# Attention on one core: rotary halves swapped by a permutation matmul, and a new order of the preparation steps

**Trace summary.** The page is one execution under the profiler, slowest core; times in us unless marked ns, Lnnn a source line. Parts: engine busy times, 40 slices in busy tenths (PEclk is TensorE's granted clock), DMA queues, the critical chain, the costliest instruction groups (busy, mean ns, idle before and its releaser), DMA issues.

```text
span 3494.8 us, 41018 instructions
## 1 busy us (share of the span) xinstructions
PE 2872.3 (82%) x13910; PEld 1723.8 (49%) x13910; DVE 2193.0 (63%) x3951; ACT 1543.3 (44%) x2263; POOL 1256.7 (36%) x737
## 2 busy tenths in 40 slices
PE   7767887788663788888973899986899886999999
PEld 3344454445441355555543466653444443666666
DVE  0698899889972655555545222214677776777776
ACT  2667666766641244444440111125877774111111
POOL 0999999999971111111104211101121110001000
PEclk9999999999766899999995899998999988999999
DMA  3111111111105344444624000010000001000000
GB/s 103 37 34 34 40 37 37 34 40 37 37 22 94 50 67 67 70 70 70 83 76 120 26 22 25 25 48 13 7 13 7 7 1 55 7 7 7 13 7 13
DMA packets 102923, 136.14 MB, mean 39 GB/s; under 512 B 13792, under 2 KB 76000, under 8 KB 101568
## 3 DMA queue, kind: packets, MB, share of 16 engines
q1 hardware_dynamic: 97360, 124.70, 16.5%
q0 software_dynamic: 5360, 8.82, 0.9%
HBM read 107.58 MB, written 25.91 MB: 38 GB/s over the span
## 4 chain that ended last, share of the span: by engine, by line
PE 57%; DVE 12%; issue 12%; POOL 8%; ACT 8%; DMA 2%; SPq 1%; DVEq 0%; ACTq 0%; POOLq 0%
PE PS L1327 7%; PE PS L2100 6%; PE PS L2118 6%; POOL Z L699 4%; PE PS L1347 3%; PE PS L1688 3%; PE PS L887 3%; POOL Z L710 3%; DVE Z L649 3%; PE PS L1737 2%; PE PS L955 2%; ACT Z L1841 2%; PE PS L912 2%; PE PS L437 2%; PE PS L469 2%
## 5 line engine op out<-in xcount | busy, mean ns | idle before, releaser
L699 POOL TENSOR_TENSOR Z<-Z 128x1024 f32<-128x1024 f32 x256 | 600.0, 2367 | 11.0 <-PE PS L469 10.9
L649 DVE TENSOR_TENSOR_SCAN Z<-PS,Z 128x1024 f32<-128x1024 f32 x256 | 583.9, 2281 | 13.6 <-ACT PS L581 13.5
L469 PE MATMUL PS<-Z 128*128 128x128 f32 x2048 | 318.1, 302 | 156.9 <-DVE Z L662 135.6
L469 PEld LDWEIGHTS PS<-Z 128*128 128x128 f32 x2048 | 258.0, 155 | 309.2 <-DVE Z L649 140.0
L581 ACT ACTIVATE PS<-Z 128x511 f32<-128x511 f32 x512 | 331.7, 682 | 91.8 <-DVE Z L649 90.9
L1039 ACT ACTIVATE Z<-PS 128x512 f32<-128x512 f32 x320 | 188.4, 594 | 327.2 <-PE PS L937 326.0
L1119 DVE TENSOR_REDUCE Z<-PS 128x1 f32<-128x512 f32 (+2 forms) x384 | 183.3, 508 | 204.4 <-PE PS L913 200.0
L2100 PE MATMUL PS<-Z 128*128 128x512 f32 x576 | 273.8, 600 | 17.5 <-DVE Z L2233 17.5
L710 POOL TENSOR_TENSOR Z<-Z 128x1024 f32<-128x1024 f32 x120 | 283.6, 2363 | 4.2 <-ACT Z L596 4.1
L437 PE MATMUL PS<-Z 128*128 128x512 f32 x512 | 253.5, 612 | 35.0 <-ACT Z L516 34.2
L2151 ACT ACTIVATE Z<-PS 128x512 f32<-128x512 f32 x144 | 85.9, 596 | 416.9 <-PE PS L2100 416.9
(11 more groups left out here) (268 smaller groups left out, 5047.2 us busy)
## 6 DMA issues: line engine op xcount, KB each, us to landing
Z<-rows_b SPq DMA_DIRECT2D x128, 256.0 KB, 3.1
Z<-scr SPq DMA_DIRECT2D x256, 128.0 KB, 7.8
scr<-Z SPq DMA_DIRECT2D x32, 384.0 KB, 2.9
Z<-in_L_ffn_expert_wv SPq DMA_DIRECT2D x4, 2048.0 KB, 17.1
rows_y<-Z SPq DMA_DIRECT2D x35, 128.0 KB, 1.7
Z<-in_L_attn_x SPq DMA_DIRECT2D x8, 512.0 KB, 8.8
Z<-in_L_ffn_expert_proj SPq DMA_DIRECT2D x4, 1024.0 KB, 14.8
rows_n<-Z SPq DMA_DIRECT2D x8, 512.0 KB, 14.6
```

The source lines that it names most:

```text
L469: ins = e.transpose(o[:, c * 128:(c + 1) * 128], self.h(k, c // 2)[:, c % 2, i * 128:(i + 1) * 128], ident)
L649: e.tensor_tensor_scan(h, a, h, 0.0, ALU.mult, ALU.add).then_inc(s["scan"], 1)
L699: e.tensor_tensor(self.h(k, f), self.du[b % 2][:, 2 * f:2 * f + 2, :], b3(self.Bs[k % 2], 1, [128, 2, 512]), ALU.mult).then_inc(s["hin"], 1)
```

**Starting point.**

| | before |
|---|---|
| time, median of 3 (range) | 3498.87 us (3493.47 to 3516.31) |
| profiled execution: its time; its span | 3496.64 us; 3494.8 us |
| mean granted clock of TensorE | 0.909 |
| PE / PEld busy | 2872.3 us (82%) / 1723.8 us (49%) |
| DVE / ACT / POOL busy | 2193.0 us (63%) / 1543.3 us (44%) / 1256.7 us (36%) |
| PE matmuls, weight loads | 13910, 13910 |

**Reference program.**

```python
def _attn(x, ln_w, ln_b, conv_w, attn_w, proj_w, n_head):      # n_head = 16, D = 16, T = 512, C = 256
    h = _layernorm(x, ln_w, ln_b)
    hc = conv_over_time(h, conv_w)                              # depthwise, 3 taps, causal
    q, k, v = jnp.split(hc @ attn_w, 3, axis=-1)                # each to (B, T, 16, 16)
    q = q * cos + _rotate_half(q) * sin                         # _rotate_half: [-x2, x1] of the halves of D
    k = k * cos + _rotate_half(k) * sin
    scores = where(causal, q @ k.T / sqrt(D), -1e30)
    y = softmax(scores) @ v
    return y.reshape(B, T, C) @ proj_w
x = x + _attn(x, ...)
```

**Modification.** The projection onto q and k with the halves of each head exchanged is gone, with its 512 columns of weights. In its place the projected tile is multiplied by a sine table whose halves are exchanged, and a matmul with a 128 x 128 permutation (`swap`) exchanges the halves of the product; VectorE then adds it to the cosine product out of PSUM, an addition that GpSimd did before from SBUF. The numbered pieces become named steps with a slot each. For batch x the steps lie between slot -12 and slot 34 of batch x - 1: the two layernorms in the last slots of the batch before that one, the transposes, the convolution in slots -3 and -2, a head group every six slots from 0 to 25, the values in 32 to 34. Batch 0 gets the same list, with its slots ahead of the first quad, and batch 1's layernorm, transposes and convolution also come before slot 0. The first stack is loaded at slot -26, behind the second head group of batch 0, and the second one at slot 10; before, both came after the whole preparation of batch 0.

```diff
-    PIECES = 44
+    PREP = (
+        (-12, ("stats",)), (-11, ("rstd",)), (-10, ("norm",)), (-9, ("stats2",)), (-8, ("rstd2",)), (-6, ("norm2",)),
+        (-5, ("flip",)), (-4, ("flipped",)), (-3, ("taps", 0)), (-2, ("taps", 1)), (0, ("heads", 0)),
+        (1, ("turned", 0)), (2, ("swap", 0)), (3, ("swapped", 0)), (4, ("high", 0)), (5, ("rest", 0)),
+        (6, ("middle", 0), ("heads", 1)), (7, ("low", 0), ("turned", 1)), (8, ("swap", 1)), (9, ("swapped", 1)),
...
+        (22, ("high", 3)), (23, ("rest", 3)), (24, ("middle", 3)), (25, ("low", 3)), (32, ("values", 0)),
+        (33, ("valued", 0), ("values", 1)), (34, ("valued", 1)))
+    EARLY = -26
...
-        self.wq = ar.take([2, 1280])
+        self.wq = ar.take([2, 768])
+        self.swap = ar.take([128])
...
-        out = [("prep", 0, p) for p in range(P)] + [("load", 0), ("load", 1)]
-        for q in range(N + L + 2):
-            b, at = divmod(q, 4)
-            if q % 2 and (q + 1) // 2 >= 2:
+        out = []
+        for n in range(self.PREP[0][0] - 40, 10 * (N + L + 2)):
+            q, u = divmod(n, 10)
+            if n == self.EARLY:
+                out.append(("load", 0))
+            if q % 2 and u == 0 and q > 0:
                 out.append(("load", (q + 1) // 2))
...
-                if b + 1 < NB:
-                    lo, hi = (min(41, -(-41 * (10 * at + i) // 29)) for i in (u, u + 1))
-                    out.extend(("prep", b + 1, p) for p in range(lo, hi))
-                    if at == 3 and u in (5, 7, 9):
-                        out.append(("prep", b + 1, 41 + (u - 5) // 2))
+            for x in range(NB):
+                out += [(what, x, *rest) for at, *steps in self.PREP if at == n - 40 * (x - 1) for what, *rest in steps]
...
 # TensorE
-            elif 9 <= p < 41 and (p - 9) % 8 < 2:
-                j4, j = (p - 9) // 8, (p - 9) % 8
-                e.wait_ge(s["hc"], b + 2)
-                o = bank(2 + 2 * j4 + j)
-                col = ((j4 // 2) + 2 * (j4 % 2) + 4 * j) * 128
-                for k in range(2):
-                    ins = e.matmul(o, self.wq[:, k, col:col + 128], self.hc[:, k, :], start=k == 0, stop=k == 1)
-                ins.then_inc(s["prod"], 1)
+        def heads(b, j4):
+            e.wait_ge(s["hc"], b + 2)
+            o = bank(b, 2 + 2 * j4)
+            col = ((j4 // 2) + 2 * (j4 % 2)) * 128
+            for k in range(2):
+                ins = e.matmul(o, self.wq[:, k, col:col + 128], self.hc[:, k, :], start=k == 0, stop=k == 1)
+            ins.then_inc(s["prod"], 1)
+        def swap(b, j4):
+            e.wait_ge(*ring.done(self.USES * b + 2 + 2 * j4))
+            e.matmul(bank(b, 3 + 2 * j4), self.swap, self.t1[:, 1, :], start=True, stop=True).then_inc(s["prod"], 1)
...
 # VectorE
-            elif 9 <= p < 41 and (p - 9) % 8 == 2:
...
-                if g:
-                    e.wait_ge(s["radd"], g)
-                for j in range(2):
-                    r = self.USES * b + 2 + 2 * j4 + j
-                    e.wait_ge(s["prod"], r + 1)
-                    e.tensor_tensor(self.t1[:, j, :], ring.buf(r), self.cs[:, 2 * (j4 % 2) + j, :],
-                                    ALU.mult).then_inc(*ring.over(r))
+        def turned(b, j4):
+            r = self.USES * b + 2 + 2 * j4
+            if r > 2:
+                e.wait_ge(*ring.done(r - 1))
+            e.wait_ge(s["prod"], r + 1)
+            for j in (1, 0):
+                ins = e.tensor_tensor(self.t1[:, j, :], ring.buf(r), self.cs[:, 2 * (j4 % 2) + j, :], ALU.mult)
+            ins.then_inc(*ring.over(r))
+        def swapped(b, j4):
+            g, r = 4 * b + j4, self.USES * b + 3 + 2 * j4
+            e.wait_ge(s["prod"], r + 1)
+            e.wait_ge(*ring.done(r - 1))
+            if g >= 2:
+                e.wait_ge(s["p3"], g - 1)
+            e.tensor_tensor(self.kr[g % 2], self.t1[:, 0, :], ring.buf(r), ALU.add).then_inc(*ring.over(r))
...
 # GpSimd
-            if at == 3:
-                e.wait_ge(*ring.done(self.USES * b + 2 + 2 * j4))
-                e.wait_ge(*ring.done(self.USES * b + 3 + 2 * j4))
-                e.tensor_tensor(r, t1[:, 0, :], t1[:, 1, :], ALU.add).then_inc(s["radd"], 1)
...
 # constants
-    sin = np.concatenate([-sin[:8], sin[8:]], axis=0)
+    sin = np.concatenate([sin[8:], -sin[:8]], axis=0)
+            "swap": np.ascontiguousarray(eye[p ^ 8]),
-    arrays["wqkv"] = np.ascontiguousarray(np.concatenate([qk, swapped, w[:, 512:768]], axis=1))
+    arrays["wqkv"] = np.ascontiguousarray(x["L0_ffn_attn_w"])
```

More of the change, by code:

```diff
@@ L725 @@
     QUADS = 4 * NB
+    PREP = (
[3 more added lines that the diff above has]
+        (6, ("middle", 0), ("heads", 1)), (7, ("low", 0), ("turned", 1)), (8, ("swap", 1)), (9, ("swapped", 1)),
+        (10, ("high", 1)), (11, ("rest", 1)), (12, ("middle", 1), ("heads", 2)), (13, ("low", 1), ("turned", 2)),
+        (14, ("swap", 2)), (15, ("swapped", 2)), (16, ("high", 2)), (17, ("rest", 2)),
+        (18, ("middle", 2), ("heads", 3)), (19, ("low", 2), ("turned", 3)), (20, ("swap", 3)), (21, ("swapped", 3)),
+        (22, ("high", 3)), (23, ("rest", 3)), (24, ("middle", 3)), (25, ("low", 3)), (32, ("values", 0)),
+        (33, ("valued", 0), ("values", 1)), (34, ("valued", 1)))
+    EARLY = -26
     def __init__(self, m):
@@ L756, in __init__ @@
         self.s = {n: m.sem("b_" + n) for n in (
-            "d_w", "d_sel", "ready", "moments", "rstd", "hn", "prod", "hc", "radd", "hi", "sub", "mid", "p3",
+            "d_w", "d_sel", "ready", "moments", "rstd", "once", "hn", "prod", "hc", "hi", "sub", "mid", "p3",
             "sc", "max", "rows", "mhi", "mrest", "mmid", "mlow", "st", "exp", "pv", "yq", "yb", "ys", "yt", "yf", "pj",
@@ L766, in order @@
     def order(self):
-        P, L, N = self.PIECES, self.LAG, self.QUADS
-        out = [("prep", 0, p) for p in range(P)] + [("load", 0), ("load", 1)]
-        for q in range(N + L + 2):
-            b, at = divmod(q, 4)
-            if q % 2 and (q + 1) // 2 >= 2:
-                out.append(("load", (q + 1) // 2))
[L774 to L799, removed]
-                if b + 1 < NB:
-                    lo, hi = (min(41, -(-41 * (10 * at + i) // 29)) for i in (u, u + 1))
-                    out.extend(("prep", b + 1, p) for p in range(lo, hi))
-                    if at == 3 and u in (5, 7, 9):
-                        out.append(("prep", b + 1, 41 + (u - 5) // 2))
@@ new lines, in order @@
+        L, N = self.LAG, self.QUADS
+        out = []
[4 more added lines that the diff above has]
+            if q % 2 and u == 0 and q > 0:
+                out.append(("load", (q + 1) // 2))
+            if 0 <= q < N:
+                out.append(("most", q, u))
+            if q % 2 == 0 and 0 < q <= N:
+                out.extend([("rows", q // 2 - 1)] if u == 0 else [("rowed", q // 2 - 1, u - 1)] if u < 5 else [])
+            if 0 <= q - L < N:
+                out.append(("weight", q - L, u))
+                if u in (5, 9):
+                    out.append(("pv", q - L, u // 6))
+            t = q - L - 1
+            if 0 <= t < N:
+                if u in (1, 2, 3, 4):
+                    out.append((("pv", t, 2), ("pved", t), ("back", t), ("backed", t))[u - 1])
+                elif u in (6, 7) and t % 2:
+                    out.append((("feature", t // 2), ("featured", t // 2))[u - 6])
+                elif u in (8, 9) and t % 4 == 3:
+                    out.append(("project", t // 4, u - 8))
+                    out.append(("projected", t // 4, u - 8))
+            for x in range(NB):
+                out += [(what, x, *rest) for at, *steps in self.PREP if at == n - 40 * (x - 1) for what, *rest in steps]
@@ L833, in sp, with low @@
         e.dma_start(self.mask, d["mask"]).then_inc(s["d_w"], 16)
+        e.dma_start(self.swap, d["swap"]).then_inc(s["d_w"], 16)
         for j in range(2):
             e.dma_start(self.pt[j][0:96], d["sel"][:, 512 * j:512 * j + 512]).then_inc(s["d_sel"], 16)
[L837 to L840, removed]
+        def low(b, j4):
+            g = 4 * b + j4
             w, which = g // 2, g % 2
@@ L859, in load @@
                                     self.d_stack[which][w % 3], 16)
-        self.walk(prep=prep, load=load)
+        self.walk(low=low, load=load)
     def pe(self, e):
         m, s, ring, ident = self.m, self.s, self.ring, self.m.ident
-        e.wait_ge(s["d_w"], 64)
+        e.wait_ge(s["d_w"], 80)
         e.wait_ge(s["ready"], 1)
[L868 to L879, removed]
-                    ins.then_inc(s["prod"], 1)
-            elif 9 <= p < 41 and (p - 9) % 8 < 2:
-                j4, j = (p - 9) // 8, (p - 9) % 8
-                e.wait_ge(s["hc"], b + 2)
-                o = bank(2 + 2 * j4 + j)
-                col = ((j4 // 2) + 2 * (j4 % 2) + 4 * j) * 128
-                for k in range(2):
-                    ins = e.matmul(o, self.wq[:, k, col:col + 128], self.hc[:, k, :], start=k == 0, stop=k == 1)
[L888 to L891, removed]
-                for j in range(2):
```

(159 more changed lines are left out.)

**Outcome.** New time over old: 0.9737, so faster.

| | before | changed |
|---|---|---|
| time, median of 4 | 3497.68 us (3493.47 to 3516.31) | 3409.99 us (3402.5 to 3413.61) |
| ratio to before, 95% interval | | 0.9737 [0.9698, 0.9775] |
| profiled execution: its time; its span | 3496.64; 3494.8 us | 3413.61; 3411.7 us |
| mean granted clock of TensorE | 0.909 | 0.912 |
| PE busy; matmuls | 2872.3 us; 13910 | 2837.5 us; 13846 |

The account below looks back on a forecast made before the run. TensorE was taken to bound the full attention pipeline, with VectorE's next-batch preparation holding it up at turns. Gains of 25 + 42 + 10 less 8 us gave 69 us, so 3430 us, 8 times in 10 between 3403 and 3465 us.

Parts of the forecast that it names:

- TensorE sets the pace, except at the turn of a batch: Attention stage: TensorE is busy throughout once the pipeline is full, but idle 7.94 us from 1360 to 1400 us.
- A turn is worth at most 13 us, of which 6 were counted: 42 us: Batch turns: dealing out layernorm singly and head groups over 26 slots gains 6 of 13 us, at seven turns.
- the discount: Batch turns: only 6 of the 13 us counted, since the convolution's pieces still sit close together.
- The clock: Batch turns: about 10.4 us at 1.2 GHz, where work takes up to twice as long, cost at most 5.2 us more.
- The swap saves 0.89 us on TensorE 28 times: 25 us: Pipelined head groups: a 128-row permutation takes half of the second projection's 1.77 us, 25 us less TensorE in all.
- the way to lose: At 28 swaps TensorE and VectorE wait for each other, 1.5 us each; with 22 us of sums, about 3505 us.
- The added sums on VectorE show with 8 us: Rotation sums moved from GpSimd to VectorE: about 0.68 us 32 times, 22 us, of which 8 us show as loss.
- The start gains 10 us: Stage start: first stacks' copies can be issued after the second group's split, at 1095.7 instead of 1106.1 us: 10 us.

**Why the prediction was right in its direction and total, and wrong in its terms.**

The kernel became faster by 87.7 us (3497.68 to 3409.99 us, ratio 0.9737 [0.9698, 0.9775]); 69 us had been forecast, to 3430 us, with a range of 3403 to 3465 us. The main cause is that layernorm and convolution of the next batch no longer stand as a burst on VectorE at the head of each batch: the old kernel with only these steps laid out singly ahead of the turn (and, with them, the value projections and the first load) took 3422.65 us where the kernel before took 3509.72 us, ratio 0.9765 [0.9714, 0.9816], and its attention stage lost 85.8 us (9.9 of them ahead of the first score matmul) of the 99.5 us that the changed kernel's lost. That the spacing is what counts shows in the changed kernel with the same steps packed into six slots ahead of the batch: a full batch took 78.3 us instead of 72.1 us, with a wait of 4.0 us for the layernorm each time. What the values alone bring was not measured.

- **TensorE sets the pace, except at the turn of a batch.** Right. A full batch took 85.4 us, and over five of them TensorE waited 18.2 us for the last convolution step and 14.1 us for a step of the row maxima queued behind the layernorm on VectorE. With the new placement both waits are gone, and idle TensorE falls from 46.4 to 17.9 us.
- **A turn is worth at most 13 us, of which 6 were counted: 42 us.** The mechanism was right, the size too small; this is the term that erred most. With layernorm, convolution and values moved alone a full batch fell by 10.8 us (85.4 to 74.6), with the whole new placement and the rotation of before by 12.0 us (to 73.4), and with the new rotation, which costs more in the old placement, by 16.8 us (88.9 to 72.1). The reason given for the discount, that the convolution's pieces still sit close together, did not show: one free slot lies between them and the first projection, and TensorE waits no more for the convolution. With the convolution in the slot right ahead of the projection it waited 0.8 us a batch.
- **The clock.** Right. Its part had been bounded at 5.2 us a turn. The granted clock over five batches was 0.94 before, with 47.6 us at 1.2 GHz, and 1.00 with the new placement, under either rotation. With the rotation of before in both, busy TensorE fell from 380.4 to 352.0 us; some 38 short records are missing in the second, worth about 4 us by an estimate from two kernels with like batches. So the clock gave back 24 to 28 us, about 5 us a turn. It had fallen behind the waits: a projection took 3.02 us right after one, 1.77 us elsewhere. The Trainium skill, "TensorE: Matmul & The Clock Gate", Part 1, says that the throttled state is the default and that activity releases it; the trace agrees in so far as the clock fell at these waits and was back at 1.00 in the full stretch from 1400 to 1420 us. The Trainium skill, "TensorE: Matmul & The Clock Gate", Terms, puts the penalty at the throttled time times the part of the pulses withheld. By that rule, with half withheld at 1.2 GHz, an estimate for the 47.6 us is 24 us, and the measured 24 to 28 us agree.
- **The swap saves 0.89 us on TensorE 28 times: 25 us.** Too large. A full batch with the second projection put back took 73.4 us against 72.1 us: 1.3 us, not 3.5. On TensorE a swap is done in 0.96 us against 1.72 us for the second projection, 0.76 and not 0.89 us less, and it needs a product that VectorE makes first: over five batches busy TensorE fell by about 13 us and idle TensorE rose by about 7 us, 3.8 of them ahead of swaps. The time with the second projection put back was 3413.04 us, not to be told from the changed kernel's. The forecast did name this wait as the way to lose, at 1.5 us a swap. It came true where the steps stand close: the swap in the placement of before made the kernel slower than before (3530.07 us, ratio 1.0064 [1.0044, 1.0084]), with 1.1 us of wait per swap on average, 3.0 us at the last one of each batch. The forecast failed to see that the spacing decides whether that wait shows, and priced the removed work as if it would all be gained.
- **The added sums on VectorE show with 8 us.** Not seen as a term of its own: VectorE's busy time over five batches rose by only 9.3 us, and whatever of it shows is already inside the 1.3 us a batch that the new rotation is worth; it was not measured apart.
- **The start gains 10 us.** Right in size for the first score: 11.3 us earlier, with the copies issued 11.0 us earlier (42.3 and 53.3 us into the stage). With the two loads put behind the preparation of batch 0 again the first score came 13.0 us later, but the whole stage was only 7.3 us longer, because the batches behind made up for a part. How much of the early load shows depends on the steps beside it: with the rotation of before and every step in its new slot the first score came only 5.0 us earlier than in the kernel before (68.2 against 73.2 us), with that rotation and the head groups in their old slots 9.9 us earlier.

The errors partly cancel: 42 us forecast for the turns against 12.0 x 5 = 60 us in the five full batches alone, and 25 us for the swap against 9.4 us in the whole stage (671.6 to 662.2 us), 6.3 of them ahead of the first score. So it is in part luck that the total came out within 20 us. That the stage lost 99.5 us and the time only 87.7 us is not explained by any experiment. The stages around it, whose code is the same, varied by up to 13 us between the profiles, and the kernel before itself had medians from 3497.68 to 3509.72 us, so the 11.8 us may be no more than that. It also stays open whether the 3 us a batch lost with the preparation in the batch's own slots come from layernorm there or from the shifted head groups.

**What to carry to other kernels.**

Where the bounding engine runs in order and holds two buffers of slack, look for short holes that recur at the same step and read which engine's queue they wait in; work of that other engine laid out one piece to a slot was worth more here (12.0 us a batch) than halving the matmuls of a projection (1.3 us). Price removed work on the bounding engine only after asking what the new instruction waits for: a matmul that was free to run early and one that needs a product made in the slot before are not the same matmul. And put a cheaper but more dependent form in only together with the room between its steps: the same swap gained 1.3 us a batch with room and lost 3.5 us without.

**What the runs showed of the hardware.**

Waits of a few microseconds cost twice, as time and as clock, and for the clock the length of the single wait counted more than the sum. Five full batches of the kernel with layernorm and convolution packed ahead of the batch, of the one with them laid singly over the batch's own slots, and of the new rotation in the old placement:

```profile
1193.10:1584.40 391.30, 353.45 (x2681) 214.59 (x2720) 257.33 (x562) 178.97 (x330) 46.25 (x40) 0.96 0.48 75
```

```profile
1183.10:1560.30 377.20, 343.92 (x2681) 207.45 (x2720) 254.62 (x562) 177.26 (x331) 46.21 (x40) 0.99 0.50 78
```

```profile
1215.60:1660.20 444.60, 367.97 (x2680) 217.13 (x2720) 257.82 (x562) 179.23 (x330) 46.21 (x40) 0.93 0.45 66
```

The first two are idle for nearly the same time, 37.8 and 33.3 us. But the packed one has a wait of 4.0 us in every batch and ran 34.0 us at 1.2 GHz, while the other has no wait over 1.0 us and ran 6.8 us there. The kernel before, with 46.4 us of idle time and waits of 3.0 to 4.1 us twice a batch, ran 47.6 us at 1.2 GHz; each time the clock fell during such a wait or at most 1.2 us after it. The changed kernel, with 17.9 us and no wait over 1.4 us, never left 2.4 GHz in its five batches. The third row has 30 us more idle time than the kernel before, and one wait of 3.0 us more a batch, at a swap: it ran 61.2 us at 1.2 GHz. A wait of that length did not always bring the clock down: of the five at swaps three did.
